# Twenty-one smaller sets of taps with three patch buffers, spread over all blocks of queries

## The edit

The 74 taps of a tile are split into 21 sets of three or four taps instead of 16 sets of four or five. There are three patch buffers (each of four taps) instead of two (each of five). The sets in the eight blocks of a turn were 3, 1, 1, 3, 3, 1, 1, 3 and are now 3, 2, 2, 3, 3, 2, 2, 4. To have room, some constants share memory with other tiles, and the matmul with zeros that opens the values' accumulation takes its moving side from other data.

```diff
-            assert NG == 16
+            PB = 3
+            assert NG % PB == 0
...
-            SETS_OF = ((0, 1, 2), (3,), (4,), (5, 6, 7))
+            SETS_IN = (3, 2, 2, 3, 3, 2, 2, 4)
...
-            G = r.sb("G", [P, 2, MAXG * 4 * HALF])
-            tapw = r.sb("tapw", [P, 2, MAXG, HALF])
+            G = r.sb("G", [P, PB, MAXG * 4 * HALF])
+            tapw = r.sb("tapw", [P, PB, MAXG, HALF])
...
-                        pool.wait_ge(patches_used[g % 2], 8 * tile + g // 2 + 1)
+                        pool.wait_ge(patches_used[g % PB], NG // PB * tile + g // PB + 1)
...
-                        if g == 1:
+                        if g == PB - 1:
...
-                        if g == 13:
+                        if g == NG - 5:
                             pool.wait_ge(tile_free, tile + 1)
...
-                    nc.tensor.matmul(p_av, zeros[:, 0:P], zeros[:, :], start=True, stop=False)
+                    nc.tensor.matmul(p_av, zeros[:, :], wp[:, 0:2, :].rearrange("p a b -> p (a b)"), start=True, stop=False)
...
-                        sets = [8 * half + k for k in SETS_OF[j]] if side else []
+                        sets = list(sets_of[NJ * half + j]) if side else []
...
-                        if side and len(sets) > 1:
+                        if side:
                             weigh(i, sets[1], step)
                             join_corners(sets[1], step)
                         top(n + 2, j % 2, 0, step)
                         weights(n + 1, (j + 1) % 2, step)
-                        if side and len(sets) > 1:
+                        if side:
                             sum_taps(i, sets[1], step)
+                        if side and len(sets) > 2:
                             weigh(i, sets[2], step)
                             join_corners(sets[2], step)
                         top(n + 2, j % 2, 1, step)
-                        if side and len(sets) > 1:
+                        if side and len(sets) > 2:
                             sum_taps(i, sets[2], step)
+                        if side and len(sets) > 3:
+                            weigh(i, sets[3], step)
+                            join_corners(sets[3], step)
+                            sum_taps(i, sets[3], step)
...
-                counts=(25, 49), parts=(5, 11), wc=w["l0_wc"], bc=w["l0_bc"], ident=w["ident"],
+                counts=(25, 49), parts=(7, 14), wc=w["l0_wc"], bc=w["l0_bc"], ident=w["ident"],
```

More of the change, by code:

```diff
@@ L1048, in attention @@
         ones = r.sb("ones", [P, 2])
-        zeros = r.sb("zeros", [P, 4 * GQ])
-        w2all = r.sb("w2all", [P, HEADS * HEADS])
+        zeros = r.sb("zeros", [P, P])
         wtop = r.sb("wtop", [P, 1])
@@ L1056, in attention @@
         qg = r.sb("qg", [P, GQ])
-        q0 = r.sb("q0", [P, 3 * QB])
         qt = r.sb("qt", [P, HEADS, QB])
+        w2all = qt[:, 0:HEADS * HEADS // QB, :].rearrange("p h q -> p (h q)")
         qt_h = r.sb("qt_h", [P, 2, HEADS, QB], F16)
@@ L1063, in attention @@
         b1s = r.sb("b1s", [P, 1])
-        own_query = r.sb("own_query", [P, HEADS, QB])
         w2 = r.sb("w2", [P, HEADS])
@@ L1071, in attention @@
         relu = r.sb("relu", [P, 4, GQ])
+        q0 = relu[:, 0, 0:3 * QB]
         xg = r.sb("xg", [P, GQ])
@@ L1099, in attention @@
             NG = len(taps)
-            assert NG == 16
+            PB = 3
+            assert NG % PB == 0
             MAXG = max(n for _, _, n in taps)
-            ring = [sum(n + 1 for _, _, n in taps[s::2]) for s in range(2)]
-            upto = [sum(n + 1 for _, _, n in taps[g % 2:g + 1:2]) for g in range(NG)]
-            SETS_OF = ((0, 1, 2), (3,), (4,), (5, 6, 7))
+            ring = [sum(n + 1 for _, _, n in taps[s::PB]) for s in range(PB)]
+            upto = [sum(n + 1 for _, _, n in taps[g % PB:g + 1:PB]) for g in range(NG)]
+            SETS_IN = (3, 2, 2, 3, 3, 2, 2, 4)
+            assert sum(SETS_IN) == NG
+            sets_of = [range(sum(SETS_IN[:b]), sum(SETS_IN[:b + 1])) for b in range(2 * NJ)]
             starts = [g for g in range(NG) if g == 0 or taps[g][0] != taps[g - 1][0]]
@@ L1119, in attention @@
             idx_loaded, wts_loaded, tile_loaded = r.sem("idx_loaded"), r.sem("wts_loaded"), r.sem("tile_loaded")
-            gathered, patches_used = ([r.sem(f"{n}{s}") for s in range(2)] for n in ("gathered", "patches_used"))
+            gathered, patches_used = ([r.sem(f"{n}{s}") for s in range(PB)] for n in ("gathered", "patches_used"))
             waited_pool, tile_summed, turned, a_copied = (r.sem(n) for n in ("waited_pool", "tile_summed", "turned", "a_copied"))
@@ L1128, in _ @@
         def _(sp):
-            for dst, srcc in ((w1[:, :], w["l2_th1"]), (b1[:, :], w["l2_bth1"]), (own_query[:, :, :], w["l2_delta"]),
-                              (w2[:, :], w["l2_th2"]), (b2c[:, :], w["l2_bth2"]), (w2all[:, :], w["l2_th2_flat"].partition_broadcast(P)),
+            for dst, srcc in ((w1[:, :], w["l2_th1"]), (b1[:, :], w["l2_bth1"]), (head_w[:, :, :], w["l2_delta"]),
+                              (w2[:, :], w["l2_th2"]), (b2c[:, :], w["l2_bth2"]), (w2all, w["l2_th2_flat"].partition_broadcast(P)),
                               (wp[:, :, :], w["l2_wp"]), (bp[:, :], w["l2_bp"])):
@@ L1135, in _ @@
                     sp.dma_start(dst, srcc).then_inc(loaded, 16)
-            sp.dma_start(q0[:, :], q[:, 0:3 * QB]).then_inc(loaded, 16)
+            sp.dma_start(q0, q[:, 0:3 * QB]).then_inc(loaded, 16)
             sp.dma_start(ksb[:, :, :], k).then_inc(k_loaded, 16)
@@ L1190, in gather @@
                             pool.sem_inc(waited_pool, 1)
-                        pool.wait_ge(patches_used[g % 2], 8 * tile + g // 2 + 1)
+                        pool.wait_ge(patches_used[g % PB], NG // PB * tile + g // PB + 1)
                         pool.sem_inc(waited_pool, 1)
-                        nc.gpsimd.dma_start(tapw[:, g % 2, 0:n, :],
-                                            side["tap_w"][first:first + n, :].partition_broadcast(P)).then_inc(gathered[g % 2], 16)
+                        nc.gpsimd.dma_start(tapw[:, g % PB, 0:n, :],
+                                            side["tap_w"][first:first + n, :].partition_broadcast(P)).then_inc(gathered[g % PB], 16)
                         for k in range(n):
                             nc.gpsimd.indirect_dma_start(
-                                G[:, g % 2, k * 4 * HALF:(k + 1) * 4 * HALF], None, side["tables"][half],
+                                G[:, g % PB, k * 4 * HALF:(k + 1) * 4 * HALF], None, side["tables"][half],
                                 bass.IndirectOffsetOnAxis(ap=idx[:, s, first + k:first + k + 1], axis=0)
-                            ).then_inc(gathered[g % 2], 16)
-                        if g == 1:
+                            ).then_inc(gathered[g % PB], 16)
+                        if g == PB - 1:
                             if not (isinstance(tile, int) and tile == NPAIR - 1):
                                 fetch_next(tile, s)
-                        if g == 13:
+                        if g == NG - 5:
                             pool.wait_ge(tile_free, tile + 1)
@@ L1481, in weigh @@
                     dve.wait_ge(wts_loaded, 16 * tile + 16)
-                dve.wait_ge(gathered[g % 2], 16 * (ring[g % 2] * tile + upto[g]))
-                corners = G[:, g % 2, 0:n * 4 * HALF].rearrange("p (m c) -> p m c", c=HALF)
+                dve.wait_ge(gathered[g % PB], 16 * (ring[g % PB] * tile + upto[g]))
+                corners = G[:, g % PB, 0:n * 4 * HALF].rearrange("p (m c) -> p m c", c=HALF)
                 at0 = (tile % 2) * (4 * T) + 4 * first
@@ L1489, in join_corners @@
                 n = taps[g][2]
-                pair = G[:, g % 2, 0:n * 4 * HALF].rearrange("p (t m) -> p t m", t=n)
+                pair = G[:, g % PB, 0:n * 4 * HALF].rearrange("p (t m) -> p t m", t=n)
                 step.link(nc.vector.tensor_tensor(pair[:, :, 0:2 * HALF], pair[:, :, 0:2 * HALF],
@@ L1497, in sum_taps @@
                 half, first, n = taps[g]
-                pair = G[:, g % 2, 0:n * 4 * HALF].rearrange("p (t m) -> p t m", t=n)
-                step.link(nc.vector.tensor_tensor(pair[:, :, 0:HALF], pair[:, :, 0:HALF], tapw[:, g % 2, 0:n, :], ALU.mult))
+                pair = G[:, g % PB, 0:n * 4 * HALF].rearrange("p (t m) -> p t m", t=n)
+                step.link(nc.vector.tensor_tensor(pair[:, :, 0:HALF], pair[:, :, 0:HALF], tapw[:, g % PB, 0:n, :], ALU.mult))
                 mine = at[:, half * HALF:(half + 1) * HALF]
@@ L1505, in sum_taps @@
                 step.link(nc.vector.tensor_reduce(into, pair[:, :, 0:HALF].rearrange("p t c -> p c t"), AX.X, ALU.add))
-                dve.sem_inc(patches_used[g % 2], 1)
+                dve.sem_inc(patches_used[g % PB], 1)
                 if g not in starts:
@@ L1525, in _ @@
             step.link(nc.vector.tensor_scalar(b1s[:, :], b1[:, :], float(np.log(PROB_SCALE)), b1[:, 0:1], ALU.add, ALU.subtract))
```

(6 more changed lines are left out.)

## The program it belongs to

```python
# layer 0, last stage, per half of the channels (5x5 = 25 taps and 7x7 = 49 taps)
val = corner(y0, x0, (1-ly)*(1-lx)) + corner(y0, x0+1, (1-ly)*lx) + corner(y0+1, x0, ly*(1-lx)) + corner(y0+1, x0+1, ly*lx)
a   = einsum('bckhw,ck->bchw', val, w.reshape(C, K))        # then a 1x1 convolution
x   = x + gn(x) * concatenate([a0, a1])
# layer 2
att = einsum('bhnd,bhdm->bhnm', q, k) * SCALE
att = softmax(einsum('bhnm,gh->bgnm', att, w_th1) + b_th1)
att = einsum('bhnm,gh->bgnm', att, w_th2) + b_th2
net = einsum('bhnm,bhmd->bhnd', att, v)
x   = x + conv1x1(relu(net), w_proj, b_proj)
```

## Baseline

| | before |
|---|---|
| median of 3 runs | 17096.14 us (17078.37 to 17113.93) |
| profiled execution | 17072.48 us, span 17070.8 us |
| granted TensorE clock, mean of the span | 0.856 |
| PE busy | 12032.0 us (70%) |
| DVE busy | 10179.4 us (60%) |
| ACT busy | 5672.3 us (33%) |
| POOL busy | 7559.0 us (44%) |
| 7100 to 9900 us (image 0's attention): PE, DVE, POOL busy, clock | 2536.68, 2183.68, 1651.87 us of 2800, 0.96 |
| 13400 to 16900 us (mostly image 1's attention): PE, DVE, POOL busy, clock | 3366.76, 1502.93, 8.38 us of 3500, 0.99 |

### Profiler output for the unedited kernel

One profiled execution on the slowest core, in us unless ns is written; L12 is line 12 of the kernel. 1 busy time (PEld: TensorE's weight loads), 2 busy tenths in 40 slices (PEclk: granted clock), 3 DMA queues, 4 the chain that ended last, 5 costly groups with the idle time before them and its releaser, 6 DMA issues. The chain is left out here.

```text
span 17070.8 us, 323938 instructions
## 1 busy us (share of the span) xinstructions
PE 12032.0 (70%) x122174; PEld 8533.0 (50%) x122174; DVE 10179.4 (60%) x16112; ACT 5672.3 (33%) x11457; POOL 7559.0 (44%) x7580
## 2 busy tenths in 40 slices
PE   2322222644444517998999999997799999999997
PEld 1000000311111103777777777775488888888885
DVE  3666666566666752777777777776244444444445
ACT  0000000000000001555555555553166666666663
POOL 3777777677777751555555556553000000000000
PEclk8666666877777758999999999998899999999999
DMA  5333333433333332233333333232200000000001
GB/s 151 103 103 111 116 102 103 129 105 105 105 105 109 104 99 94 76 84 84 82 83 83 84 83 84 82 84 84 79 3 3 3 3 3 3 4 3 3 3 51
DMA packets 649418, 1238.25 MB, mean 73 GB/s; under 512 B 333458, under 2 KB 365202, under 8 KB 644556
## 3 DMA queue, kind: packets, MB, share of 16 engines
q0 software_dynamic: 360960, 994.30, 20.2%
q1 hardware_dynamic: 239584, 206.73, 4.0%
q10 hardware_dynamic: 47488, 17.32, 0.4%
HBM read 1135.86 MB, written 117.63 MB: 73 GB/s over the span
## 5 line engine op out<-in xcount | busy, mean ns | idle before, releaser
L1436 DVE TENSOR_REDUCE at_ntop<-at_p_s 128x1 f32<-128x1024 f32 x2060 | 2519.4, 1223 | 2909.2 <-PE at_p_s L1239 2707.8
L1253 PE MATMUL at_p_mix<-at_mixw,at_prob 128*128 128x128 f32 x32768 | 4136.3, 280 | 0.4 <-issue 0.3
L1253 PEld LDWEIGHTS at_p_mix<-at_mixw,at_prob 128*128 128x128 f32 x32768 | 3993.2, 195 | 248.0 <-issue 19.7
L1385 ACT ACTIVATE at_att<-at_p_mix 128x512 f32<-128x512 f32 x4096 | 2423.2, 596 | 3370.2 <-PE at_p_mix L1253 3369.5
L1197 POOL DMA_INDIRECT at_G<-tab_b,at_idx x2368 | 2578.1, 1089 | 721.4 <-issue 712.0
L453 POOL DMA_INDIRECT db_G<-tab_b,db_idx x2368 | 2357.6, 996 | 778.5 <-issue 721.0
L1239 PE MATMUL at_p_s<-at_ksb,at_qt_h 128*128 128x512 f16 x8240 | 2179.9, 388 | 470.5 <-ACT at_prob L1374 367.8
L453 POOL DMA_INDIRECT da_G<-tab_a,da_idx x2176 | 2194.6, 1009 | 704.6 <-issue 663.4
L1374 ACT ACTIVATE at_prob<-at_p_s,at_bias 128x1024 f32<-128x1024 f32 x2060 | 2294.5, 1114 | 66.8
L1279 PEld LDWEIGHTS at_p_net<-at_att,at_vsb 128*64 128x64 f32 x65536 | 1987.1, 139 | 311.8 <-issue 311.6
L1279 PE MATMUL at_p_net<-at_att,at_vsb 128*64 128x64 f32 x65536 | 2092.7, 224 | 0.0
(11 more groups left out here) (245 smaller groups left out, 11707.7 us busy)
## 6 DMA issues: line engine op xcount, KB each, us to landing
at_tapw<-in_l_tap_b POOLq DMA_DIRECT2D x320, 160.0 KB
db_G<-tab_b,db_idx POOLq DMA_INDIRECT x2368, 2.7
at_G<-tab_b,at_idx POOLq DMA_INDIRECT x2368
da_G<-tab_a,da_idx POOLq DMA_INDIRECT x2176, 2.7
at_tapw<-in_l_tap_b POOLq DMA_DIRECT2D x192, 128.0 KB
tab_b<-fimg SPq DMA_DIRECT2D x16, 1089.0 KB
xh<-gn_xout SPq DMA_DIRECT2D x8, 2048.0 KB, 6.3
v<-qkv_vs SPq DMA_DIRECT2D x16, 1024.0 KB, 4.6
```

Source lines behind the costliest of these rows:

```text
L1253: last = nc.tensor.matmul(p_mix[:, m % MIXB, t, :], prob[:, j % 2, keys:keys + PT], mixw[:, j % 2, keys // CH, :, :].rearrange("p h q -> p ...
L1385: nc.scalar.activation(att[:, j, m * MB:(m + 1) * MB, :, :].rearrange("p t h q -> p (t h q)"), p_mix[:, m % MIXB, :, :].rearrange("p t k - ...
L1436: nc.vector.tensor_reduce(ntop[:, parity, c:c + 1], p_s[:, c % 2, :], AX.X, ALU.max, negate=True).then_inc(chunk_top, 1)
```

## Measured

Faster: a run takes 0.96% less time than it did.

| | before | after |
|---|---|---|
| median | 17095.68 us (17078.37 to 17113.93, 4 runs) | 16932.75 us (16923.06 to 16944.34, 4 runs) |
| ratio | | 0.9904, 95% interval 0.9892 to 0.9917 |
| profiled span | 17070.8 us | 16933.9 us |
| granted TensorE clock, mean of the span | 0.856 | 0.861 |
| busy: PE, DVE, ACT, POOL | 12032.0, 10179.4, 5672.3, 7559.0 us | 11972.5, 10324.7, 5643.7, 7518.6 us |

The kernel is 163 us or 1% faster. VectorE's busy time grew by 145 us, so what went away must be waiting.

A forecast was written before the change was run, and what follows sets the result against it. VectorE sets the loop's pace: chain 142.1, gathers 4, scores 2, loop's end 4.5 us make 152.6 us per turn, 3.5 us less, 112 us over 32 turns; forecast 16985 us, range 16820 to 17140 us.

The forecast's parts named there:

- the price and the profit: Image 0's attention loop: five more sets add 7.4 us to VectorE's chain, waits shrink, 3.5 us less per turn.
- I leave 4 of the 10.9 us: VectorE's waits for gathers per turn: three buffers and smaller bursts let GpSimd run ahead, 4 of 10.9 us stay.
- The feared shortage: Last block's four sets, first block's three: gathers still late, turn 160.5 us, 17237 us; slower by over 0.2%: 0.17.
- the waits for scores come in blocks with a single set, where TensorE is the slower one; with two sets in each, 2 of 6.0 us stay: VectorE's waits for TensorE's scores in single-set blocks: a second set there cuts them from 6.0 to 2 us per turn.
- a set, whatever its taps, 1.48 us: VectorE's side task: each set costs a fixed 1.48 us besides 0.64 us per tap; five sets add 7.4 us.

## Review

### Why the prediction was right, and where it was off

**The main cause.** The kernel gained 163 us because VectorE no longer waits for gathers: 140.2 us in 2000 before (10.9 us per turn), none after. With the sets as they now are, the third buffer did that. With everything else as in the changed kernel, but GpSimd held to a reach of two buffers, 7.6 us per turn were back, a turn took 156.3 us instead of 151.9, and the kernel stood at 0.9985 of before instead of 0.9904. Of the gain, 0.8 of 1.0% is the third buffer's reach. What it would be worth with the 16 larger sets of before is not known, as three buffers of five taps did not fit.

**Right: the price and the profit both lie on VectorE's chain.** The prediction set five more sets at 7.4 us per turn against waits that go away, and expected a turn of 152.6 us. It was 151.9 us. Over thirty turns VectorE's own chain grew by 8.9 us per turn (134.7 to 143.6), and its waits fell by 13.6 us (21.9 to 8.3). The sum came out 0.7 us per turn away, but from terms that erred in both directions, so its closeness is partly luck: waits for gathers came out 4 us below the forecast, those for scores over 2 us above it, the chain 1.5 us above. The saving per turn was 4.7 us where 3.5 was forecast, in part because a turn before was 156.6 us by SyncE's once-per-turn instruction and not 156.1.

**Off: "I leave 4 of the 10.9 us" for gathers.** None stayed. In the changed kernel GpSimd still idles 332.3 us of 2000 for a buffer, 25 us per turn: with three buffers it is ahead wherever VectorE looks. The feared shortage in the last and first block of a turn, the way to a slower kernel, did not come, not even with five sets in one block.

**Half right, and too small: "the waits for scores come in blocks with a single set, where TensorE is the slower one; with two sets in each, 2 of 6.0 us stay".** The place was right. Over thirty turns of the kernel before, 5.2 us per turn of waits for scores fall in a block with a single set or at the first chunk of the block behind it, as here behind the first and the second such block of a group:

```profile
9511.56 1.23 DVE L1436 TENSOR_REDUCE at_ntop<-at_p_s 128x1 f32<-128x1024 f32 x1 [1.66 <-PE at_p_s L1239]
...
9524.40 1.22 DVE L1436 TENSOR_REDUCE at_ntop<-at_p_s 128x1 f32<-128x1024 f32 x1 [0.50 <-PE at_p_s L1239]
```

In the changed kernel 0.3 us is left at these places. But 4.9 us in all stayed, because the step left out the blocks with values. TensorE is the slower engine there as well, by more: 5.8 us per chunk of scores against 3.1 us without values, 21 us per block against 12 to 13. So the changed kernel has a wait of 3.0 us per turn that the kernel before does not have, in the first block of the second group, which holds values and three sets:

```profile
9618.05 1.22 DVE L1488 TENSOR_TENSOR at_G<-at_G,at_wts 128x1024 f32<-128x1024 f32 x1
...
9622.67 1.22 DVE L1438 TENSOR_REDUCE at_ntop<-at_p_s 128x1 f32<-128x1024 f32 x1 [2.22 <-PE at_p_s L1241]
```

For the same reason the spread counts for little. The changed kernel with its sets crowded as before (4, 1, 1, 4, 4, 1, 1, 5) took 0.9913 of before against 0.9904; it waits for scores at the old places again, 6.0 us per turn. The kernel before with two sets in every block lost all but 2.0 of its 10.9 us for gathers and gained nothing, 1.0009, as its waits for scores and at the loop's end rose together from 10.5 to 21.2 us per turn.

Open is the part of TensorE's clock in the waits for scores. Over the thirty turns the granted clock was 0.96 before and 0.98 after, and TensorE's busy time for the same matmuls fell by 2.2 us per turn, as much as the waits for scores did. No run keeps the two apart.

**Off: "a set, whatever its taps, 1.48 us".** From 16 to 21 sets VectorE's chain grew by 1.8 us per set in the changed kernel, and by 1.5, as forecast, in two other kernels with the same 21 sets: the one held to a reach of two buffers and the one with crowded sets, with chains of 142.0 and 142.1 us. So a set's price depends on what stands around it. From 21 to 24 sets, in blocks of 4, 2, 2, 4, the chain grew by 2.2 us, 0.7 per set. The traces split this in two. VectorE's busy time rose by 4.6 us per turn for the first five sets and by 0.9 us for the next three; the rest of the chain, short idle times between its instructions, by 4.4 and 1.3 us. Such idle time stands between sets that follow each other directly: before the weighing 33.2 us of 2000 in the changed kernel and 2.9 us before. And the sum over three taps is cheaper than a tap's share. The lines are the changed kernel's timeline, a set of three and one of four:

```profile
9535.59 0.38 DVE L1507 TENSOR_REDUCE at_part<-at_G 128x64 f32<-128x192 f32 x1
...
9557.72 0.61 DVE L1507 TENSOR_REDUCE at_part<-at_G 128x64 f32<-128x256 f32 x1
```

How much of the busy time is fixed time per instruction was not measured by itself. The Trainium skill's page "VectorE: DVE Perf Modes", section "The TRN2 errata — SBUF-src ops pay a fixed extra latency per instruction", gives `58 + FD/Accel` cycles at 0.96 GHz and a measured fixed term of about 150 cycles, 0.16 us. The weighing here takes 1.48, 1.22 and 0.95 us for 1280, 1024 and 768 elements, which leaves 0.1 to 0.2 us at no elements; that agrees with the larger figure.

**What bounds the loop now.** TensorE's own work comes to about 4 x 21 + 4 x 12.3 = 133 us per turn, with the projections and the loop's end close to 140; image 1's attention, which has no side task, runs from 12254 to 16727 us in the kernel before, 139.8 us per turn. So by this estimate about 12 us per turn are left for any rearrangement of the side task. It compares two clocks: 0.98 was granted in image 0's loop of the changed kernel, 0.99 in that attention.

### What to carry to other kernels

When a consumer waits for loads while the engine that issues them idles too (here 431.6 us of 2000 in the kernel before, until a buffer came back), compare the time of one refill, from the buffer's release to the landing, with the work that the other buffers hold: here 9.8 us against one set. One more buffer, even if smaller buffers and more pieces pay for it, can be the cheap way. And before work is spread evenly over steps, list what each other engine needs in each step: here a turn cost about the sum of the longer ones, and an even load beside an uneven one lost, 240 us between two orders of the same 24 sets.

### What was not expected of the hardware

A sum over three taps of 64 channels (192 elements per partition) took 0.37 us in the mean of the changed kernel, over four (256 elements) 0.60 us in both kernels, and over five (320 elements) 0.71 us in the kernel before. So the step from three to four costs 0.22 us and from four to five 0.11 us. The runs don't say why.
